# Cross attention in a decoder layer: scores as single fp32 products of the whole y and context, context loads released by the scores

## The chip, the core and the metric

The kernel runs on one core of a Trainium2 chip. The core has TensorE (PE, its weight loads shown apart as PEld), VectorE (DVE), ScalarE (ACT), GpSimd (POOL) and SyncE (SP, which here only issues DMAs). The metric is the device time of one execution in microseconds, lower is better. Three runs of the kernel before took 1274.71 to 1280.89 us, with a median of 1275.23.

## The reference

One decoder layer on x of shape (32, 64, 256): a recurrent memory, a cross attention with a context of the same shape, and a mixture of 64 experts, each followed by a residual add and a layer norm. The change is in the cross attention alone. Its reference, with x taken as (b, c, n) = (32, 64, 256), is:

```python
q = jnp.einsum('oc,bcn->bon', Wq, x)
kv = jnp.einsum('oc,bcm->bom', Wkv, context)
k, v = jnp.split(kv, 2, axis=1)          # 8 heads of 64 each
sim = jnp.einsum('bhdi,bhdj->bhij', q, k)
attn = jax.nn.softmax(sim, axis=-1)
out = jnp.einsum('bhij,bhdj->bhid', attn, v)
out = jnp.transpose(out, (0, 1, 3, 2)).reshape(b, HIDDEN, -1)
return jnp.einsum('oc,bcn->bon', Wout, out) + bout[None, :, None]
```

The channel dimension is 64 and both sequences have 256 entries, so each head of each batch has a 256 x 256 matrix of scores.

## The kernel before

The kernel does not form q and k. For each head it makes once a 64 x 64 product of Wq and Wk (MS) and of Wv and Wout (NS_). For each batch it then makes y = MS x, for all heads at once, and z = context NS_. The scores of a head are y times the context, and the output is the sum over heads of attention times z.

TensorE multiplies either in a rounded form of fp32 (the helper `r` marks an operand as it, type fp32r, one product) or in full fp32. To keep the precision with the rounded form, an operand is split in two halves, a rounded high one and the rest as the low one. So x becomes XH and XL, and the context CHI and CLO (both on GpSimd, lines 1386 to 1401), and y becomes YH (ScalarE, line 1351) and YL (DVE, line 1444). The scores are then YH CHI + YH CLO + YL CHI (lines 1293 to 1298).

The work is a software pipeline over 32 batches, written as one function `slot` for each engine, called for k = 0 to 15 for each pair of batches (`run`, line 1206). Batch q of the pair has the heads hh = 0 to 7. At even hh, TensorE does in this order: the scores of two heads, one in each half of its rows (64 channels each), into two of the four banks psS0x to psS3x; a piece of z for this batch (hh = 0 and 2) or of y for the next batch (hh = 4 and 6), all into the one bank psF; the transposes of two earlier heads (line 1316); and, in the odd slot that follows, the products of two still earlier heads with z, into psU (line 1329). DVE takes the maximum of the scores (L1458), ScalarE the exponential with its sum (L1369), DVE the reciprocal (L1475), GpSimd the multiplication (L1410), and DVE and ScalarE copy the transposes out of PSUM (L1340 and L1376). When the heads of a batch are through, DVE adds psU and the bias to x (L1468 and L1471) between the maximum and the reciprocal of the slot hh = 6; only then may TensorE begin to fill psU for the next batch (it waits on `outputs_read`).

The bank psF holds y until YL has been made from it: `y_ready`, counted up by YL, is what TensorE waits for ahead of the second piece of y and ahead of z. XX, CC and all their halves have two buffers, one for even and one for odd batches. SP loads a batch's x and context twice, into both halves of the partitions (lines 1224 to 1233), as soon as the split of the batch two before has read the buffer. The order on every engine is that of the code; nothing is planned.

Of the kernel before, what the change touches and what calls it, by code (L numbers as in the profile page):

```python
# [24 lines left out]
ACT = mybir.ActivationFunctionType  # L25
ALU = mybir.AluOpType
AX = mybir.AxisListType

P = 128
# [1091 lines left out]
NKEY = DM  # L1121


def cross_attention(nc, ctx, x1, dram, ident, norm, preload):

    sb = lambda n, s: ctx.enter_context(nc.sbuf_tensor(n, s, F32))
    sem = lambda n: ctx.enter_context(nc.semaphore(n))
    r = lambda ap: ap.bitcast(F32R)
    TURN, COPY, ADD = 4, 4, 7
    Z_AT, Y_AT, STATS = (0, 2), (4, 6), 11  # L1130
    X_SPLIT, C_SPLIT = 0, 3
    RS_ = 4
    RE, RA = 8, 8
    PAIRS = HEADS // 2
# [13 lines left out]
    CC = sb("CC", [P, 2, NKEY])  # L1148
    CHI = sb("CHI", [P, 2, NKEY])
    CLO = sb("CLO", [P, 2, NKEY])  # L1150
    YH = sb("YH", [P, 2, PAIRS, NKEY])
    YL = sb("YL", [P, 2, PAIRS, NKEY])
    Z = sb("Z", [P, 2, 2, HEADS * HD])
    E = sb("E", [P, RE, 2, NKEY])
    AT = sb("AT", [P, RA, 2, NKEY])
# [4 lines left out]
    psF = ps("psF")  # L1160
    psS = [ps(f"psS{i}x") for i in range(RS_)]
# [11 lines left out]
    x_split = sem("x_halves_ready")  # L1173
    c_split = sem("ctx_halves_ready")
    y_psum = sem("y_in_psum")
    y_hi = sem("y_hi")
    y_ready = sem("y_ready")
    z_psum = sem("z_in_psum")
    z_ready = sem("z_ready")
    sim_ready = sem("score_pairs_in_psum")  # L1180
# [19 lines left out]
    def rows(x, b2):  # L1200
        return x[64 * b2:64 * b2 + 64]

    with nc.Block() as block:
# [13 lines left out]
        @block.sync  # L1217
        def _(sp):
            sp.dma_start(WQ[:, :, :], dram["Wq"].rearrange("(c p) k -> p c k", p=P)).then_inc(w_in, 16)
            sp.dma_start(WKV[:, :, :], dram["Wkv"].rearrange("(c p) k -> p c k", p=P)).then_inc(w_in, 16)  # L1220
            sp.dma_start(WO[:, :], dram["Wout"]).then_inc(w_in, 16)
            sp.dma_start(bout[:, :], dram["bout"].rearrange("(p o) -> p o", o=1)).then_inc(w_in, 16)

            def load(it, q, wait):

                if wait:
                    sp.wait_ge(x_split, it * 2 + (q - 1))
                    sp.wait_ge(c_split, it * 2 + (q - 1))
                for half in range(2):
                    sp.dma_start(rows(XX, half)[:, q, :], rows(x1, q)[:, bass.ds(it, 1), :]  # L1230
                                 .rearrange("p i d -> p (i d)")).then_inc(x_in[q], 16)
                    sp.dma_start(rows(CC, half)[:, q, :], dram["ctx"][bass.ds(it * 2 + q, 1), :, :]
                                 .rearrange("b s d -> (b s) d")).then_inc(c_in[q], 16)
            load(0, 0, False)
            load(0, 1, False)
            preload(sp)
            with sp.Fori(1, ITER) as it:
                load(it, 0, True)
                load(it, 1, True)

        @block.tensor
        def _(pe):
            pe.wait_ge(w_in, 64)
            for i in range(4):
                mm = pe.transpose(psS[0][:, i * HD:(i + 1) * HD], WO[:, i * P:(i + 1) * P], ident[0:HD, 0:HD])
            mm.then_inc(wprep_pe, 1)
            for half in range(2):
                for h in range(HEADS):
                    a = rows(WQ, h % 2)[:, h // 2, :]
                    mm = pe.matmul(rows(psM[h % 2], half)[:, h // 2 * HD:(h // 2 + 1) * HD], a, rows(WKV, h % 2)[:, h // 2, :],  # L1250
                                   start=True, stop=True)
# [33 lines left out]
            def slot(it, k, first, last):  # L1285
                q, hh = divmod(k, 8)
                if k < 16 and hh % 2 == 0:

                    pe.wait_ge(c_split, it * 2 + (q + 1))
                    pe.wait_ge(y_ready, it * 4 + (2 * q + hh // 4 + 1))  # L1290
                    if not first or k >= RS_:
                        pe.wait_ge(exp_done, it * 16 + (k - RS_ + 2))
                    for ib in range(2):
                        for n, (y, c) in enumerate(((YH, CHI), (YH, CLO), (YL, CHI))):
                            for d in range(2):
                                mm = pe.matmul(psS[(k + d) % RS_][:, ib * NKEY:(ib + 1) * NKEY],
                                               r(rows(y, d)[:, q, hh // 2, ib * P:(ib + 1) * P]), r(rows(c, d)[:, q, :]),
                                               start=n == 0, stop=n == 2)
                    mm.then_inc(sim_ready, 1)
                t = k - TURN  # L1300
                if t % 2 == 0 and (not first or t >= 0) and t < 16:
                    pe.wait_ge(norm_done, it * 16 + (t + 2))
                    if not first or t >= 2:
                        at_wait(pe, it, t - 2)
                if k < 16 and hh % 2 == 0:
                    if hh in Z_AT:
                        z_piece(it, q, Z_AT.index(hh))
                    if hh in Y_AT and not (last and q == 1):
                        y_piece(it + q, 1 - q, Y_AT.index(hh), True)
                if t % 2 == 0 and (not first or t >= 0) and t < 16:  # L1310
                    for d in range(2):
                        for jb in range(2):
                            for ib in range(2):
                                for half in range(2):
                                    at = (4 * d + 2 * jb + ib) * HD
                                    mm = pe.transpose(psA[half][:, at:at + HD], rows(E, half)[:, (t + d) % RE, ib, jb * P:(jb + 1) * P],  # L1316
                                                      rows(ident, half)[:, half * HD:(half + 1) * HD])
                    mm.then_inc(t_psum, 1)
                a = k - ADD
                if a % 2 == 0 and (not first or a >= 0) and a < 16:  # L1320
                    at_wait(pe, it, a)
                    qa, ha = divmod(a, 8)
                    pe.wait_ge(z_ready, it * 4 + (2 * qa + 2))
                    if ha == 0 and (not first or qa >= 1):
                        pe.wait_ge(out_read, it * 2 + qa)
                    for jb in range(2):
                        for d in range(2):
                            h = ha + d
                            mm = pe.matmul(rows(psU, d)[:, :], Z[:, qa % 2, jb, h * HD:(h + 1) * HD],  # L1329
                                           AT[:, (a + d) % RA, jb, :], start=ha == 0 and jb == 0, stop=ha == 6 and jb == 1)  # L1330
                    mm.then_inc(av_done, 1)
# [11 lines left out]
        def _(act):  # L1343
# [3 lines left out]
            def y_high(it, q, p, wait):  # L1347
                act.wait_ge(y_psum, it * 4 + (2 * q + p + 1))
                if p == 0 and wait:
                    act.wait_ge(sim_ready, it * 8 + (4 * q - 4))  # L1350
                act.activation(r(YH[:, q, 2 * p:2 * p + 2, :].rearrange("p h n -> p (h n)")), psF[:, :],
                               ACT.Copy).then_inc(y_hi, 1)

            def slot(it, k, first, last):
                q, hh = divmod(k, 8)
# [27 lines left out]
        def _(pool):  # L1383
# [9 lines left out]
            def split_c(it, q, wait):  # L1393

                pool.wait_ge(c_in[q], it * 32 + 32)
                if wait:
                    pool.wait_ge(sim_ready, it * 8 + (4 * q - 4))
                    pool.wait_ge(z_psum, it * 4 + (2 * q - 2))
                pool.tensor_tensor(r(CHI[:, q, :]), CC[:, q, :], one[:, :].broadcast_to((P, NKEY)), ALU.mult).then_inc(split_own, 1)
                pool.wait_ge(split_own, it * 4 + (2 * q + 2))  # L1400
                pool.tensor_tensor(r(CLO[:, q, :]), CC[:, q, :], CHI[:, q, :], ALU.subtract).then_inc(c_split, 1)
# [18 lines left out]
        def _(dve):  # L1420
# [17 lines left out]
                lo = heads(NS_[HD:P, :], e)  # L1438
                dve.tensor_tensor(r(lo), half(psN[e][HD:P, :]), lo, ALU.subtract).then_inc(wprep, 1)

            def y_low(it, q, p):
                dve.wait_ge(y_hi, it * 4 + (2 * q + p + 1))
                part = lambda x: x[:, q, 2 * p:2 * p + 2, :].rearrange("p h n -> p (h n)")
                dve.tensor_tensor(r(part(YL)), psF[:, :], part(YH), ALU.subtract).then_inc(y_ready, 1)

            def tile_stats(i):

                dve.wait_ge(out_read, i * 2 + 2)
# [3 lines left out]
            def slot(it, k, first, last):  # L1452
                q, hh = divmod(k, 8)
                if k == STATS and not first:
                    tile_stats(it - 1)
                if k < 16:
                    dve.wait_ge(sim_ready, it * 8 + (k // 2 + 1))
                    dve.tensor_reduce(NM[:, k % RE, :], psS[k % RS_][:, :].rearrange("p (i j) -> p i j", i=2), AX.X,  # L1458
                                      ALU.max, negate=True).then_inc(max_ready, 1)
                    if hh - 1 in Y_AT and not (last and q == 1):  # L1460
                        y_low(it + q, 1 - q, Y_AT.index(hh - 1))
                a = k - (ADD + 7)
                if a in (0, 8) or (a in (-8, -16) and not first):
                    qb = a // 8
# [12 lines left out]
                if t % 2 == 0 and (not first or t >= 0) and t < 16:  # L1477
                    if not first or t >= RA:
                        dve.wait_ge(av_done, it * 8 + (t - RA) // 2 + 1)
                    turn_out(dve, it, t, 0, at_dve, dve.tensor_copy)  # L1480
            for p in range(2):
                y_low(0, 0, p)
            run(dve, slot, ADD + 1)
            tile_stats(ITER - 1)

# [555 lines left out]
```

## Time and profile before

| what | value |
|---|---|
| median of three runs | 1275.23 us |
| the profiled execution | 1273.98 us |
| its span in the trace | 1271.8 us |
| mean granted TensorE clock | 0.867 |
| TensorE busy, share of the span | 1069.4 us, 84% |
| VectorE busy | 782.1 us, 61% |
| GpSimd busy | 615.9 us, 48% |
| ScalarE busy | 573.0 us, 45% |
| DMA | 27.19 MB, mean 21 GB/s |

A time given for an instruction is how long it ran in the profiled execution. "Idle before" is how long its engine had nothing to do ahead of it, and the name behind the arrow is what it waited for. TensorE's records of products overlap, since a product starts while the one before it still drains, so the distance from start to start tells the pace. A full fp32 product appears as two records. In the granted clock, 1.00 is 2.4 GHz and 0.50 is 1.2 GHz. The cross attention lies between 434 and about 884 us, its steady part between about 477 and 859 us.

### The profile page before, as it was taken

The page shows a single profiled execution, that of the slowest core. Times are in us where ns is not written, and L with a number is a line of the kernel's source. Part 1 is how long each engine was busy: PE and PEld are TensorE (multiplying, and loading weights), DVE is VectorE, ACT ScalarE, POOL GpSimd, SP SyncE. Part 2 cuts the span into 40 slices and gives each one's busy share as a digit, 9 for nine tenths or more (in the row PEclk, how much of TensorE's full clock was granted, in tenths as well). Part 3 has the DMA queues.
Part 4 walks back from the last instruction along what each step waited for, and adds up shares of the span by engine and source line. Part 5 has one row for each costly group of instructions (what it writes and reads, how often), then busy time and mean ns, then how long its engine had stood idle before and what let it go on. Part 6 is the DMA issues. An engine that isn't in the chain of part 4 may idle for free. (4 is left out here: it accounts for less than half of the span.)

```text
span 1271.8 us, 30523 instructions
## 1 busy us (share of the span) xinstructions
PE 1069.4 (84%) x11096; PEld 804.2 (63%) x11096; DVE 782.1 (61%) x1769; ACT 573.0 (45%) x1695; POOL 615.9 (48%) x781
## 2 busy tenths in 40 slices
PE   5993788888775289999999999999719999999993
PEld 3451566667654266666666666666618888888883
DVE  1368665446555667787787777777564454444445
ACT  1442111111111178888888888888502222222222
POOL 2232977667561158777777777786456000000000
PEclk8976676857755689999999999999659999999997
DMA  3002000000103140000000000000900000000001
GB/s 99 1 1 2 2 2 2 3 2 3 68 2 104 46 122 19 17 25 17 17 24 18 17 23 19 17 17 2 99 0 1 1 1 1 1 0 0 1 1 66
DMA packets 64701, 27.19 MB, mean 21 GB/s; under 512 B 45425, under 2 KB 64177, under 8 KB 64241
## 3 DMA queue, kind: packets, MB, share of 16 engines
q1 hardware_dynamic: 64624, 26.13, 9.6%
q8 instruction: 53, 0.87, 0.3%
q14 instruction: 24, 0.19, 0.1%
HBM read 19.80 MB, written 2.12 MB: 17 GB/s over the span
## 5 line engine op out<-in xcount | busy, mean ns | idle before, releaser
L1410 POOL TENSOR_TENSOR E<-E,RI 128x512 f32<-128x512 f32 x256 | 263.6, 1040 | 100.2 <-DVE RI L1475 99.8
L1329 PE MATMUL psU<-AT,Z 128*64 128x256 f32 x1024 | 138.6, 391 | 6.9 <-DVE x L1471 6.0
L1980 DVE TENSOR_TENSOR up_early<-up_early,e 128x512 f32<-128x512 f32 (+1 forms) x68 | 46.8, 688 | 155.6 <-PE e L1894 147.5
L1947 ACT ACTIVATE up_early<-e 128x512 f32<-128x512 f32 (+1 forms) x68 | 40.6, 598 | 214.6 <-PE e L1894 214.6
L1502 POOL MEMSET ln3eps<- 128x1 f32 x1 | 0.1, 98 | 276.8 <-POOLq L1870 276.8
L1340 DVE COPY AT<-psA 128x512 f32<-128x512 f32 x128 | 88.5, 692 | 59.6 <-PE psA L1316 57.3
L1910 PE MATMUL e<-down_parts,HH 128*128 128x256 f32 (+1 forms) x544 | 108.9, 283 | 0.7 <-DVE HL L1959 0.7
L1894 PE MATMUL e<-XTH,UH 128*128 128x512 f32 (+1 forms) x256 | 101.1, 395 | 1.7 <-PEq L1649 1.6
L1894 PE MATMUL e<-XTH,UL 128*128 128x512 f32 (+1 forms) x256 | 100.3, 392 | 0.0
L1894 PE MATMUL e<-XTL,UH 128*128 128x512 f32 (+1 forms) x256 | 99.7, 389 | 0.0
L1316 PEld LDWEIGHTS psA<-ident,E 64*128 64x128 f32 x2048 | 73.5, 138 | 32.9 <-issue 22.7
L1910 PEld LDWEIGHTS e<-down_parts,HH 128*128 128x128 f32 (+1 forms) x544 | 89.1, 191 | 4.6 <-issue 1.1
L1316 PE MATMUL psA<-ident,E 64*128 64x64 f32 x2048 | 90.9, 228 | 0.9 <-POOL E L1410 0.8
L1329 PEld LDWEIGHTS psU<-AT,Z 128*64 128x64 f32 x1024 | 64.8, 136 | 33.8 <-issue 10.3
L753 PE MATMUL psE<-sqr,ones 128*128 128x32 f32 x128 | 34.8, 361 | 51.9 <-DVE sqr L851 51.8
L1910 PE MATMUL e<-down_parts,HL 128*128 128x256 f32 (+1 forms) x272 | 76.9, 283 | 0.0
L1376 ACT ACTIVATE AT<-psA 128x512 f32<-128x512 f32 x128 | 76.1, 594 | 1.7 <-PE psA L1316 1.7
L753 PEld LDWEIGHTS psE<-sqr,ones 128*128 128x128 f32 x128 | 27.6, 266 | 73.4 <-DVE sqr L851 68.4
L792 ACT ACTIVATE psE<-psE 128x32 f32<-128x32 f32 x64 | 11.6, 182 | 130.6 <-PE psE L753 130.6
L1369 ACT ACTIVATE E<-psS2x,NM 128x256 f32<-128x256 f32 x128 | 59.5, 470 | 22.7 <-DVE NM L1458 22.7
L1369 ACT ACTIVATE E<-psS3x,NM 128x256 f32<-128x256 f32 x128 | 59.5, 469 | 17.3 <-DVE NM L1458 17.3
L1369 ACT ACTIVATE E<-psS0x,NM 128x256 f32<-128x256 f32 x128 | 59.5, 469 | 16.5 <-DVE NM L1458 16.5
(340 smaller groups left out, 3258.2 us busy)
## 6 DMA issues: line engine op xcount, KB each, us to landing
x_tok<-in_x_dram SPq DMA_DIRECT2D x2, 2048.0 KB, 8.3
XX<-x SPq DMA_DIRECT2D x64, 64.0 KB, 2.0
CC<-in_ctx_dram SPq DMA_DIRECT2D x64, 64.0 KB, 2.2
up_late<-in_L_ffn_w_up_dram SPq DMA_DIRECT2D x6, 512.0 KB, 8.4
F<-path_weights_rows SPq DMA_DIRECT2D x2, 1024.0 KB, 6.1
down<-in_L_ffn_w_down_dram SPq DMA_DIRECT2D x1, 2048.0 KB, 8.7
out_dram<-x SPq DMA_DIRECT2D x4, 512.0 KB, 4.2
neural_weights<-path_weights_rows SPq DMA_DIRECT2D x1, 1024.0 KB, 4.8
```

Source lines behind the costliest of these rows:

```text
L753: pe.matmul(psE[:, 0:NB], ones[:, :], sqr[:, :], start=True, stop=True).then_inc(err_ready, 1)
L792: act.activation(SUR, psE[:, 0:NB], ACT.Sigmoid, scale=1.0 / (1.0 + 1e-6)).then_inc(sur_ready, 1)
L1316: mm = pe.transpose(psA[half][:, at:at + HD], rows(E, half)[:, (t + d) % RE, ib, jb * P:(jb + 1) * P], rows(ident, half)[:, half * HD:(hal ...
L1329: mm = pe.matmul(rows(psU, d)[:, :], Z[:, qa % 2, jb, h * HD:(h + 1) * HD], AT[:, (a + d) % RA, jb, :], start=ha == 0 and jb == 0, stop=ha ...
L1340: copy(to, psA[half][:, :].rearrange("p (x i) -> p x i", i=HD)).then_inc(engine_sem, 1)
L1369: ex = act.activation(E[:, k % RE, ib, :], psS[k % RS_][:, ib * NKEY:(ib + 1) * NKEY], ACT.Exp, bias=NM[:, k % RE, ib:ib + 1], accum_out=R ...
L1376: turn_out(act, it, t, 1, at_act, lambda o, i: act.activation(o, i, ACT.Copy))
L1410: pool.tensor_tensor(E[:, k % RE, :, :], E[:, k % RE, :, :], RI[:, k % RE, :].unsqueeze(2).broadcast_to((P, 2, NKEY)), ALU.mult).then_inc( ...
L1894: mm = pe.matmul(bk[2 * (c % 2) + v][:, :], r(a), r(b), start=n == 0, stop=n == 3 * KD - 1)
L1910: mm = pe.matmul(bk[6 + i // 2][:, i % 2 * DM:(i % 2 + 1) * DM], r(h[0:rows(c), c % 3, i * P:(i + 1) * P]), r(down_part(w, c)), start=c == ...
L1947: act.activation(SG[0:rows(c), c % 2, :], bk[2 * (c % 2)][P - rows(c):P, :], ACT.Silu).then_inc(sg_ok, 1)
L1980: dve.tensor_tensor(h, SG[0:rows(c), c % 2, :], bk[2 * (c % 2) + (c < NC)][0:rows(c), :], ALU.mult)\
```

## The change

- The scores (line 1293 after) are full fp32 products of Y and CC, one product where there were three on halves. Both ib halves and both heads stay: four instructions in place of twelve.
- YH and YL become one buffer Y. ScalarE copies psF into it and counts up `y_ready` itself. DVE's `y_low` and the semaphore `y_hi` are gone.
- CHI and CLO are still made, for z. GpSimd's wait for the scores ahead of them is gone, since the scores no longer read them.
- The scores read CC itself. SP therefore waits, ahead of the loads of a batch, for the scores of the batch two before (`sim_ready`) in place of its split (`c_split`).

```diff
-    YH = sb("YH", [P, 2, PAIRS, NKEY])
-    YL = sb("YL", [P, 2, PAIRS, NKEY])
+    Y = sb("Y", [P, 2, PAIRS, NKEY])
...
                 if wait:
                     sp.wait_ge(x_split, it * 2 + (q - 1))
-                    sp.wait_ge(c_split, it * 2 + (q - 1))
+                    sp.wait_ge(sim_ready, it * 8 + (4 * q - 4))
...
                     for ib in range(2):
-                        for n, (y, c) in enumerate(((YH, CHI), (YH, CLO), (YL, CHI))):
-                            for d in range(2):
-                                mm = pe.matmul(psS[(k + d) % RS_][:, ib * NKEY:(ib + 1) * NKEY],
-                                               r(rows(y, d)[:, q, hh // 2, ib * P:(ib + 1) * P]), r(rows(c, d)[:, q, :]),
-                                               start=n == 0, stop=n == 2)
+                        for d in range(2):
+                            mm = pe.matmul(psS[(k + d) % RS_][:, ib * NKEY:(ib + 1) * NKEY],
+                                           rows(Y, d)[:, q, hh // 2, ib * P:(ib + 1) * P], rows(CC, d)[:, q, :],
+                                           start=True, stop=True)
                     mm.then_inc(sim_ready, 1)
...
-                act.activation(r(YH[:, q, 2 * p:2 * p + 2, :].rearrange("p h n -> p (h n)")), psF[:, :],
-                               ACT.Copy).then_inc(y_hi, 1)
+                act.activation(Y[:, q, 2 * p:2 * p + 2, :].rearrange("p h n -> p (h n)"), psF[:, :],
+                               ACT.Copy).then_inc(y_ready, 1)
...
                 pool.wait_ge(c_in[q], it * 32 + 32)
                 if wait:
-                    pool.wait_ge(sim_ready, it * 8 + (4 * q - 4))
                     pool.wait_ge(z_psum, it * 4 + (2 * q - 2))
...
-            def y_low(it, q, p):
-                dve.wait_ge(y_hi, it * 4 + (2 * q + p + 1))
-                part = lambda x: x[:, q, 2 * p:2 * p + 2, :].rearrange("p h n -> p (h n)")
-                dve.tensor_tensor(r(part(YL)), psF[:, :], part(YH), ALU.subtract).then_inc(y_ready, 1)
...
-                    if hh - 1 in Y_AT and not (last and q == 1):
-                        y_low(it + q, 1 - q, Y_AT.index(hh - 1))
...
-            for p in range(2):
-                y_low(0, 0, p)
```

On TensorE, the score block of one slot stands in the order of before as these twelve instructions (psS2x and psS3x are the banks of the two heads; the waits are named in brackets):

```order
L1296 MATMUL psS2x<-CHI,YH 128x256 [waits exponentials_ready,y_ready,ctx_halves_ready]
L1296 MATMUL psS3x<-CHI,YH 128x256
L1296 MATMUL psS2x<-CLO,YH 128x256
L1296 MATMUL psS3x<-CLO,YH 128x256
L1296 MATMUL psS2x<-CHI,YL 128x256
L1296 MATMUL psS3x<-CHI,YL 128x256
L1296 MATMUL psS2x<-CHI,YH 128x256
L1296 MATMUL psS3x<-CHI,YH 128x256
L1296 MATMUL psS2x<-CLO,YH 128x256
L1296 MATMUL psS3x<-CLO,YH 128x256
L1296 MATMUL psS2x<-CHI,YL 128x256
L1296 MATMUL psS3x<-CHI,YL 128x256
```

In the changed kernel the block of the slot hh = 6 has four, and behind them stand, as before, the second piece of y, the transposes and the products with z, the first of which waits for the residual add (`outputs_read`):

```order
L1293 MATMUL psS2x<-CC,Y 128x256 [waits exponentials_ready]
L1293 MATMUL psS3x<-CC,Y 128x256
L1293 MATMUL psS2x<-CC,Y 128x256
L1293 MATMUL psS3x<-CC,Y 128x256
L1195 REGISTER_ALU [waits attention_ready]
L1266 REGISTER_ALU [waits turned_by_act,turned_by_dve]
L1269 MATMUL psF<-XH,MS 128x256 [waits y_ready]
L1269 MATMUL psF<-XL,MS 128x256
L1269 MATMUL psF<-XH,MS 128x256
L1269 MATMUL psF<-XL,MS 128x256
L1313 MATMUL psA<-ident,E 128x64 x16
L1326 MATMUL psU<-AT,Z 64x256 [waits z_ready,outputs_read,turned_by_act,turned_by_dve]
```

The block is a third as long in instructions; the order behind it has not moved.

On DVE, in the slots k = 5 to 7 of a batch, before (RI is the reciprocal, AT the copy of the transposes, x the residual add):

```order
L1458 TENSOR_REDUCE NM<-psS1x 128x2 [waits score_pairs_in_psum]
L1444 TENSOR_TENSOR YL<-psF,YH 128x512 [waits y_hi]
L1475 RECIPROCAL RI<-RS 128x2 [waits exponentials_ready]
L1458 TENSOR_REDUCE NM<-psS2x 128x2 [waits score_pairs_in_psum]
L1468 SCALAR_TENSOR_TENSOR x<-psU,bout,x 64x256 [waits pairs_of_heads_added]
L1471 TENSOR_TENSOR x<-x,psU 64x256 [waits outputs_half_read]
L1475 RECIPROCAL RI<-RS 128x2 [waits exponentials_ready]
L1340 COPY AT<-psA 128x8x64 [waits attention_turned,pairs_of_heads_added]
L1458 TENSOR_REDUCE NM<-psS3x 128x2 [waits score_pairs_in_psum]
L1444 TENSOR_TENSOR YL<-psF,YH 128x512 [waits y_hi]
L1475 RECIPROCAL RI<-RS 128x2 [waits exponentials_ready]
```

and in the changed kernel:

```order
L1449 TENSOR_REDUCE NM<-psS1x 128x2 [waits score_pairs_in_psum]
L1464 RECIPROCAL RI<-RS 128x2 [waits exponentials_ready]
L1449 TENSOR_REDUCE NM<-psS2x 128x2 [waits score_pairs_in_psum]
L1457 SCALAR_TENSOR_TENSOR x<-psU,bout,x 64x256 [waits pairs_of_heads_added]
L1460 TENSOR_TENSOR x<-x,psU 64x256 [waits outputs_half_read]
L1464 RECIPROCAL RI<-RS 128x2 [waits exponentials_ready]
L1337 COPY AT<-psA 128x8x64 [waits attention_turned,pairs_of_heads_added]
L1449 TENSOR_REDUCE NM<-psS3x 128x2 [waits score_pairs_in_psum]
L1464 RECIPROCAL RI<-RS 128x2 [waits exponentials_ready]
```

The two subtractions YL have gone, and everything else keeps its place; the residual add still stands behind the maximum of psS2x.

On SP, the loads of one batch inside the loop, before:

```order
L1230 ISA [waits ctx_halves_ready,x_halves_ready]
L1230 DMA XX<-x 64x256
L1232 ISA
L1232 DMA CC<-in_ctx_dram 64x256
L1230 DMA XX<-x 64x256
L1232 DMA CC<-in_ctx_dram 64x256
```

and in the changed kernel:

```order
L1226 ISA [waits x_halves_ready]
L1228 ISA [waits score_pairs_in_psum]
L1228 DMA XX<-x 64x256
L1230 ISA
L1230 DMA CC<-in_ctx_dram 64x256
L1228 DMA XX<-x 64x256
L1230 DMA CC<-in_ctx_dram 64x256
```

The four transfers stand in the same order behind a wait for other semaphores.

## Rows read from the trace of the kernel before

**Rows 1.** Windows: busy time of each engine (instructions), granted clock, DMA share, GB/s

```profile
412.30:416.00 3.70, 3.70 (x27) 3.49 (x27) 0.00 (x0) 0.00 (x0) 0.00 (x0) 1.00 0.02 4
...
439.30:441.90 2.60, 2.60 (x66) 2.41 (x64) 0.76 (x2) 0.38 (x1) 2.13 (x4) 0.50 0.41 101
...
477.00:859.00 382.00, 364.92 (x4348) 252.39 (x4347) 299.88 (x682) 331.21 (x1116) 299.81 (x335) 1.00 0.07 19
```

**Rows 2.** Waits, 477 to 859 us: total us, times, longest

```profile
PE psF L1271 <- DVE YL L1444: 11.1, 28, 0.5
...
PEld psF L1282 <- DVE YL L1444: 6.0, 27, 0.2
...
PE psU L1329 <- DVE x L1471: 4.7, 14, 0.3
```

**Rows 3.** Order in time, TensorE: start, us, instruction, idle before

```profile
701.82 0.38 PE L1296 MATMUL psS0x<-CHI,YH 64*128 64x256 f32 x1
...
702.73 0.39 PE L1271 MATMUL psF<-XH,MS 128*128 128x256 f32 x1
...
704.03 1.08 PE L1329 MATMUL psU<-AT,Z 128*64 128x256 f32 x8
...
705.05 0.38 PE L1296 MATMUL psS2x<-CHI,YH 64*128 64x256 f32 x1
...
706.34 0.38 PE L1271 MATMUL psF<-XH,MS 128*128 128x256 f32 x1 [0.32 <-DVE YL L1444]
...
708.06 1.08 PE L1329 MATMUL psU<-AT,Z 128*64 128x256 f32 x8 [0.34 <-DVE x L1471]
...
709.08 0.38 PE L1296 MATMUL psS0x<-CHI,YH 64*128 64x256 f32 x1
...
710.09 0.50 PE L1282 MATMUL psF<-NS_,CHI 128*128 128x512 f32 x1
...
718.86 0.38 PE L1296 MATMUL psS2x<-CHI,YH 64*128 64x256 f32 x1
...
721.75 1.08 PE L1329 MATMUL psU<-AT,Z 128*64 128x256 f32 x8
...
722.76 0.38 PE L1296 MATMUL psS0x<-CHI,YH 64*128 64x256 f32 x1
```

**Rows 4.** Order in time, memory stage; then groups of weight loads, 477 to 859 us

```profile
412.32 1.97 PE L1011 MATMUL psB<-Wo,KQ 128*128 128x256 f32 x8
...
414.13 1.84 PE L1003 MATMUL psB<-ones,W 128*128 128x1 f32 x16
...
L1329 PEld LDWEIGHTS psU<-AT,Z 128*64 128x64 f32 x889 | 56.3, 136 | 28.7 <-issue 8.5
...
L1296 PEld LDWEIGHTS psS2x<-CLO,YH 64*128 64x128 f32 x112 | 20.8, 186 | 0.0
```

**Rows 5.** Order in time, preparation of the attention weights

```profile
439.65 0.31 PE L1250 MATMUL psF<-WKV,WQ 64*64 64x64 f32 x1
...
439.66 0.31 PE L1250 MATMUL psS1x<-WKV,WQ 64*64 64x64 f32 x1
...
439.76 0.31 PE L1250 MATMUL psF<-WKV,WQ 64*64 64x64 f32 x1
```

**Rows 6.** Order in time, DVE and ScalarE

```profile
704.96 0.61 ACT L1351 ACTIVATE YH<-psF 128x512 fp32r<-128x512 f32 x1
...
706.28 0.67 DVE L1458 TENSOR_REDUCE NM<-psS2x 128x2 f32<-128x512 f32 x1
...
720.09 0.67 DVE L1458 TENSOR_REDUCE NM<-psS2x 128x2 f32<-128x512 f32 x1
```

**Rows 7.** Order in time, SP and GpSimd, around the loads; then the page's landing times

```profile
706.35 0.51 SPq L1230 DMA_DIRECT2D XX<-x  x1
...
712.18 0.61 POOL L1389 TENSOR_TENSOR XH<-XX,one 128x256 fp32r<-128x256 f32 x1
...
XX<-x SPq DMA_DIRECT2D x64, 64.0 KB, 2.0
```

More of the change, by code:

```diff
@@ L1175, in cross_attention @@
     y_psum = sem("y_in_psum")
-    y_hi = sem("y_hi")
     y_ready = sem("y_ready")
```

## The prediction

> **What bounds the kernel now.** I read the page first, then the busy times over windows, the waits, and the order in time of one batch. The change touches only the cross attention, 449 to about 884 us. In the 382 us of its steady part the windows show TensorE busy 364.9, ScalarE 331.2, DVE 299.9 and GpSimd 299.8, all at the full granted clock [rows 1]. So TensorE sets the pace and every other engine has room. The waits say what is left of TensorE's idle time: 11.1 us behind YL at the y products, with 6.0 us more at the weight loads of z, and 4.7 us behind the residual add at L1471 [rows 2].
>
> One batch in time shows where each of them falls [rows 3]. I name a "slot" the stretch from one score block to the next, two heads; there are four to a batch (hh = 0, 2, 4, 6). In the slot hh=4 the score block runs from 701.82 to 702.73, 0.91 us; y and the transposes take 1.30 until 704.03; the products with V take 1.02 until 705.05. That is 3.23 us without a gap. In the slot hh=6 TensorE stands still twice: the second half of y starts at 706.34 and not at 705.05 + 0.91 = 705.96, since psF is still read by YL, and the products with V start at 708.06 and not at 706.34 + 1.30 = 707.64, since they wait for the residual add of the batch before. This slot lasts 4.03 us here and 3.90 in the next batch (718.86 to 722.76). In the slot hh=0, z starts 1.01 after the scores instead of 0.91: again YL.
>
> **The score block.** It had six pairs of products on rounded halves; it gets two pairs of full fp32 products. The nearest row is the block with V: four fp32 products of 256 columns, two at a time side by side, which the profile shows as eight records, 1.02 us from start to next start [rows 3]. Eight such records with 128 weight columns, not side by side, take 1.81 us in the memory stage, at the same full clock [rows 1, 4]; each record is thus about 0.213 us of streaming, and four pairs are 0.85 plus entry and exit. Do two fp32 products in the two row groups run beside each other at all? In the preparation, psF and psS1x are filled from different row groups, with the same column group, in the same precision: their records start 0.01 apart and the next pair 0.10 to 0.11 later, at half clock, where one record alone streams 2 x 64 columns in 0.107 us [rows 1, 5]. So they do. The block with V loads 64 weight columns, the scores 128: loads last 136 ns and 186 ns on average [rows 4], and the first load of a block is exposed. I add some 0.03 of the difference of 0.05: the new block is 1.02 + 0.03 = 1.05 us, **+0.14 a slot**. Lower bound 1.02 (+0.11), upper bound 1.10 (+0.19), if the load of every second record also shows.
>
> Two rules of the Trainium skill bear on this. The page "FP8 and Floating Point Precision", section TensorE Precision Notes, has true fp32 as four passes through the array. The two records of 0.213 us a product agree (2 x 512 cycles at 2.4 GHz). Counted purely in passes it is eight against six, +0.21 a slot; the rows say less, since the old block needs 0.91 for 0.64 of streaming. The page "TensorE: Matmul & The Clock Gate", section Weight-path perf modes — Fast Weight Load (FWL) and DoubleRow, gives the fast load only to weights that are not fp32. This speaks against the change.
>
> The trace bounds that load: sixteen fp32 products of one column with 128 weight columns take 1.84 us with entry and exit, 0.115 each at most [rows 4]. It hides behind 0.213 of streaming.
>
> **YL and its wait.** 64 subtractions leave DVE, which is no bound. The first half of Y is then ready when ScalarE ends at 704.96 + 0.61 = 705.57, and the score block of the slot hh=6 would end at 705.05 + 1.05 = 706.10. So the wait before the second half of y goes. In hh=0 the 0.10 before z goes too.
>
> What is late next in hh=6? The products with V, which wait for L1471. That add follows in DVE's order the maximum of this slot's scores. DVE starts that maximum 1.23 us after the slot's score block (706.28 - 705.05; 720.09 - 718.86), and V's products start 1.78 and 1.66 after it [rows 3, 6]. With YL gone, DVE waits for the scores only. By the block with V, results are out 1.08 after its first start; with the longer load and the wake-up I take 1.15. V's products then start 1.15 + 1.78 = 2.93 (or 2.81) after the score block, against 3.01 (2.89) now: 0.08 earlier. TensorE would be free for them at 1.05 + 1.30 = 2.35. So of 0.38 to 0.55 us of wait at y, nearly all comes back as a wait one block later, and this slot's longer score block is hidden in it as well.
>
> **The context loads.** SP now holds the four transfers of batch b+2 until the last scores of batch b are issued, some 706.2; now it has issued the second XX, of batch b+3, at 706.35. One issue takes 0.51; for two with their gaps I take 1.3, and a transfer lands 2.0 after its issue [rows 7]: 706.2 + 1.3 + 2.0 = 709.5. The split that needs it starts at 712.18. It costs nothing with 2.7 us of slack. The CC copy, issued after it, is first split three slots on. Behind SP's wait stand only the loads of the following batch. For batches 2 and 3, SP comes from the expert weights' loads at 452.93 anyway. The waits taken from GpSimd and ScalarE were long met.
>
> **The sum.** Per batch: three slots x 0.14 = +0.42; z's wait -0.10; slot hh=6 -0.08; together +0.24 us. Times 32 batches: +7.7 us. The first blocks run at half clock, where the block grows by some 0.3 each for four blocks, and two long YL waits there shrink by about 0.6 each: nothing. The profiled execution took 1273.98 us around its span of 1271.8; 1273.98 + 7.7 = 1281.7. The median of before is 1275.23, 1.25 above that; I put the forecast between 1281.7 and 1282.9: **1282 us**.
>
> **Rivals.**
> 1. *Eight passes for six* (the page's count above as a mechanism): the block costs +0.21, 1.12 us, since the old one's overheads recur in full. 3 x 0.21 - 0.10 - 0.01 = +0.52 a batch, +17 us: 1291. For it: the old pace is near streaming (0.12 a pair against 0.107). Against it: the 1.02 of the block with V. 0.13.
> 2. *Faster, the whole YL wait comes back.* If DVE, freed of 0.69 us, got the residual add done within 2.35 us of the score block, hh=6 would be 1.05 + 1.30 + 1.02 = 3.37, 0.53 to 0.66 less than now: 0.42 - 0.10 - 0.60 = -0.28 a batch, -9 us: 1265. It decides where the add stops waiting for the maximum of the same slot; DVE's order speaks against it. 0.08.
> 3. *No measurable change:* the block is as short as V's (1.02, +0.11) and the maximum starts 0.04 earlier: 3 x 0.11 - 0.10 - 0.12 = +0.11, +4 us: 1278. Nothing excludes it. 0.22.
> 4. *The fp32 row pairs run one after the other:* 8 x 0.213 + 0.2 = 1.9, +1.0 in three slots and about +0.7 in hh=6: +3.6 a batch, 1390. Rows 5 speak against it. 0.04.
> 5. *The loads come late:* the second XX would have to land over 2.7 us later than worked out, and holds GpSimd by the excess, 1 us a batch for each us: 1290 at a lateness of 2.9 or so. 0.03.
>
> **How the numbers follow.** The forecast's own case has 0.50, with its band 1279 to 1286 from the two ends of the block. 0.5% of the median, 6.4 us, is what can be told from no change: below 1268.9 is faster, above 1281.6 slower. Faster is rival 2: 0.08. Slower: rivals 1, 4, 5 (0.20) and a bit over half of the forecast's case (0.29): 0.49. The rest, 0.43, is within. Eight in ten lie from 1273 (between rivals 2 and 3) to 1293 (beyond rival 1).
>
> **What would show it.** Right: score block 1.05 us from start to the next product's start, twice two records per product; no wait of psF on Y; the wait of V's products behind L1471 grown from about 5 us to some 15 us; DVE's maximum in hh=6 1.15 after the scores; 45 us less of DVE; no wait of GpSimd for XX or CC. Wrong: a block under 1.0 or over 1.1, a slot hh=6 under 3.7, or a new wait at XH or CHI on a DMA.

## The result, and the profile after

Over six runs the changed kernel takes 1287.75 us (median; 1283.94 to 1291.0), the kernel before 1275.57. The ratio is 1.0081, with a 95% interval of 1.0059 to 1.0104. The change costs 7.5 to 13.3 us. The forecast was 1282 us, slower, with a range of 1273 to 1293.

The profiled execution has a span of 1286.8 us, 15.0 more than before. Not all of that is the change. The first load of the attention's weights is issued at 438.9 us in place of 434.0, so 4.9 us lie in the memory stage, which did not change; in the other eight kernels of this study it stands anywhere from 434.6 to 438.4. From that load to the start of the last residual add (892.5 us before, 907.5 after), the attention takes 468.6 us in place of 458.5. That is +10.1 us, and it agrees with the ratio.

The page of the changed kernel: first the busy time, then the 40 slices of TensorE and DVE.

```profile
span 1286.8 us, 29351 instructions
...
PE 1087.2 (84%) x10584; PEld 795.6 (62%) x10584; DVE 745.0 (58%) x1705; ACT 573.4 (45%) x1695; POOL 616.4 (48%) x781
...
PE   5993777889875299999999999999709999999993
...
DVE  1367665445556656666666666667564444444445
```

DVE has lost 37 us of work, TensorE has gained 18. The kernel has become slower by less than that, since part of the gain fell into time in which TensorE had waited. The windows and the waits of the steady part, which answer to [rows 1, 2], follow. The windows are for 477 to 859 us, the waits for 477 to 869, since the same 28 batches take 10 us longer:

```profile
477.00:859.00 382.00, 369.61 (x3802) 236.92 (x3800) 260.62 (x610) 323.04 (x1087) 291.55 (x325) 1.00 0.07 19
```

```profile
PE psU L1326 <- DVE x L1460: 10.5, 28, 0.5
...
PE psF L1269 <- issue: 2.1, 13, 0.2
```

The waits for YL are gone. In their place TensorE waits 10.5 us for the residual add, where it was 4.7 [rows 2]; over 477 to 859 us alone it is 9.9.

One slot hh = 6 of an even batch and the block after it, in order of time on TensorE (start, duration, instruction), answer to [rows 3]:

```profile
715.39 0.48 PE L1293 MATMUL psS2x<-CC,Y 64*128 64x256 f32 x1
715.39 0.48 PE L1293 MATMUL psS3x<-CC,Y 64*128 64x256 f32 x1
715.71 0.38 PE L1293 MATMUL psS2x<-CC,Y 64*128 64x256 f32 x1
...
715.92 0.38 PE L1293 MATMUL psS2x<-CC,Y 64*128 64x256 f32 x1
...
716.14 0.38 PE L1293 MATMUL psS2x<-CC,Y 64*128 64x256 f32 x1
...
716.45 0.39 PE L1269 MATMUL psF<-XH,MS 128*128 128x256 f32 x1
...
718.37 1.08 PE L1326 MATMUL psU<-AT,Z 128*64 128x256 f32 x8 [0.55 <-DVE x L1460]
719.39 0.48 PE L1293 MATMUL psS0x<-CC,Y 64*128 64x256 f32 x1
```

In the even batch the two heads' products start together (715.39 both). Each product has two records, and the four pairs of records follow each other in steps of 0.32, 0.21 and 0.22 us, with 0.31 from the last to the next product: the block takes 1.06 us. The second half of y follows it at once. Then the products with V (those with z, into psU) wait 0.55 us. In the odd batches the second half of y does not follow at once. There it starts 1.30 us after the block's start, and the products with V wait 0.19:

```profile
729.53 0.48 PE L1293 MATMUL psS2x<-CC,Y 64*128 64x256 f32 x1
...
730.83 0.38 PE L1269 MATMUL psF<-XH,MS 128*128 128x256 f32 x1 [0.17 <-issue]
...
732.39 1.08 PE L1326 MATMUL psU<-AT,Z 128*64 128x256 f32 x8 [0.19 <-DVE x L1460]
```

DVE in the stretch of the even batch, answering to [rows 6]:

```profile
716.57 0.69 DVE L1449 TENSOR_REDUCE NM<-psS2x 128x2 f32<-128x512 f32 x1 [0.66 <-PE psS3x L1293]
717.29 0.48 DVE L1457 SCALAR_TENSOR_TENSOR x<-psU,bout,x 64x256 f32 x1
717.80 0.42 DVE L1460 TENSOR_TENSOR x<-x,psU 64x256 f32 x1
```

DVE is idle for 0.66 us until the scores are there. It starts the maximum 1.18 after the score block, and the add stands behind it.

For all runs I read the length of each slot as the distance from one score block's first product to the next one's. Medians over the steady batches, in us; the first number is for even, the second for odd batches where they differ. In hh = 6 of the changed kernel the two instructions of the add start 0.72 and 1.23 us after the maximum in the even batch shown, and 0.60 and 1.10 in the next. The code writes the add to the other half of the partitions there; no run tests whether this is the cause.

| kernel | hh=0 | hh=2 | hh=4 | hh=6 | a batch, mean | attention |
|---|---|---|---|---|---|---|
| before | 3.30 / 3.33 | 3.23 | 3.23 | 4.03 / 3.90 | 13.73 | 458.5 |
| after | 3.38 | 3.38 | 3.39 | 4.00 / 3.87 | 14.09 | 468.6 |
| before, loads late | 3.30 / 3.33 | 3.23 | 3.23 | 4.03 / 3.90 | 13.73 | 457.8 |
| before, no YL | 3.23 | 3.23 | 3.23 | 3.84 / 3.78 | 13.49 | 449.6 |
| after, YL kept | 3.38 | 3.38 | 3.39 | 4.03 / 3.90 | 14.11 | 470.9 |
| before, add first | 4.17 / 4.51 | 3.23 | 3.23 | 3.62 / 3.83 | 14.52 | 481.9 |
| after, add first | 3.38 | 3.38 | 3.39 | 3.39 / 3.61 | 13.65 | 454.7 |
| after, YL kept, add first | 4.37 / 4.51 | 3.38 | 3.39 | 3.62 | 14.82 | 491.7 |
| after, add first, split later | 3.38 | 3.38 | 3.39 | 3.39 | 13.53 | 451.0 |
| before, one product | 2.75 | 3.08 | 2.92 / 3.15 | 3.75 / 3.85 | 12.66 | 424.9 |

### The profile page after: what moved, and what is told of

Read it like the earlier page. It is cut to its first block and busy times, and to the rows that moved or that the text cites. A ratio compares the mean times of both kernels' runs of the same rounds, so it can differ in the third digit from the quotient of the medians.

```text
span 1286.8 us, 29351 instructions
## 1 busy us (share of the span) xinstructions
PE 1087.2 (84%) x10584; PEld 795.6 (62%) x10584; DVE 745.0 (58%) x1705; ACT 573.4 (45%) x1695; POOL 616.4 (48%) x781
## 5 line engine op out<-in xcount | busy, mean ns | idle before, releaser
L1293 PE MATMUL psS1x<-CC,Y 64*128 64x256 f32 x256 | 73.1, 406 | 0.0
L1293 PE MATMUL psS0x<-CC,Y 64*128 64x256 f32 x256 | 73.1, 406 | 0.0
L1293 PE MATMUL psS2x<-CC,Y 64*128 64x256 f32 x256 | 72.6, 404 | 0.0
L1293 PE MATMUL psS3x<-CC,Y 64*128 64x256 f32 x256 | 72.6, 404 | 0.0
```

## The experiments

The theory after the result: the longer score block costs 0.15 to 0.16 us in three slots of a batch, and in one of them it covers a wait of 0.08 for YL. In the fourth TensorE waits for the residual add in any case, so neither the longer block nor YL's removal moves that slot much. The rivals: the late loads cost part of it; YL's removal gave back what its wait rows say; something other than the add holds the slot hh = 6.

GpSimd's wait for the scores, which the change also takes out, was not tested alone. In the steady part of the kernel before, GpSimd's only waits are for the reciprocals (78.3 us).

**The loads alone.** To the kernel before, the new wait of SP is added:

```diff
                     sp.wait_ge(c_split, it * 2 + (q - 1))
+                    sp.wait_ge(sim_ready, it * 8 + (4 * q - 4))
```

> The kernel before with the loads of x and context also waiting for the scores of the batch two before, as in the changed kernel; nothing else moved. It shows the late loads alone. Theory: no effect, since the second XX lands about 2.5 us before its split starts: the time of before within 0.3%, about 1275, slots of 3.31, 3.23, 3.23 and 3.90/4.03 us as before, and no wait of GpSimd for XX or CC. Rival (part of the slowdown of 0.8% is the late loads): +3 us or more, with such a wait.

Measured: 1276.92 us, ratio 1.0003 (0.9992 to 1.0015), every slot as before, and the wait for YL at the same size:

```profile
PE psF L1272 <- DVE YL L1445: 11.2, 28, 0.5
```

The late loads cost nothing. In the changed kernel itself, SP issues the second XX after the scores of hh = 6, and GpSimd splits it 4.5 us later:

```profile
717.90 0.60 SPq L1228 DMA_DIRECT2D XX<-x  x1
```

```profile
722.41 0.61 POOL L1386 TENSOR_TENSOR XH<-XX,one 128x256 fp32r<-128x256 f32 x1
```

With 2.0 us to landing that leaves 2.5 us. No wait of GpSimd on a DMA is among the waits of the steady part.

**YL's removal alone, with the old score block.** The third product takes YH in place of YL, so the scores lack y's low half, and ScalarE releases psF:

```diff
-                        for n, (y, c) in enumerate(((YH, CHI), (YH, CLO), (YL, CHI))):
+                        for n, (y, c) in enumerate(((YH, CHI), (YH, CLO), (YH, CHI))):
...
-                               ACT.Copy).then_inc(y_hi, 1)
+                               ACT.Copy).then_inc(y_ready, 1)
...
-                    if hh - 1 in Y_AT and not (last and q == 1):
-                        y_low(it + q, 1 - q, Y_AT.index(hh - 1))
...
```

> The kernel before with the score block as long as it was (six pairs of rounded products), but without YL: the third product of each pair takes YH in its place (a wrong score, same work), and ScalarE releases psF. It shows the removal of YL alone. Theory (the wait comes back one block later): z in hh=0 starts 0.10 earlier, the maximum of hh=6 starts about 1.04 after the scores in place of 1.23, so the products with V 0.19 earlier; -0.29 a batch, -9 us, and -1 at the start: 1265; the wait of TensorE for the add grows from 5 to about 14 us. Rival (the whole YL wait comes back as time): -0.7 a batch, -22 us: 1253. Rival (YL cost nothing): 1275.

Measured: 1267.89 us, ratio 0.9940 (0.9918 to 0.9962), -0.24 a batch. Both rivals fall: of some 17 us in the wait rows for YL, 5 to 10 us came back. The maximum of hh = 6 starts 1.02 us after the scores, as the theory had it (1.04). But its row was wrong in one point, as the wait for the add did not grow:

```profile
PE psF L1271 <- POOL E L1410: 6.7, 14, 0.5
...
PE psU L1329 <- DVE x L1469: 4.4, 14, 0.3
```

In every second batch a third wait decides: the second half of y stands in TensorE's order behind the wait for GpSimd's multiplications of heads 2 and 3, and in GpSimd's order the split of the context stands between them. TensorE, then GpSimd:

```profile
715.81 0.38 PE L1296 MATMUL psS2x<-CHI,YH 64*128 64x256 f32 x1
...
717.26 0.38 PE L1271 MATMUL psF<-XH,MS 128*128 128x256 f32 x1 [0.48 <-POOL E L1410]
```

```profile
714.51 0.61 POOL L1399 TENSOR_TENSOR CHI<-CC,one 128x256 fp32r<-128x256 f32 x1
715.20 0.73 POOL L1401 TENSOR_TENSOR CLO<-CC,CHI 128x256 fp32r<-128x256 f32 x1
715.89 2.04 POOL L1410 TENSOR_TENSOR E<-E,RI 128x512 f32<-128x512 f32 x2
```

This wait was there before too, under YL's name. In the odd batches of the kernel before, the second half of y also starts 1.45 us after the scores (here 1.46, from 718.86 in [rows 3]). YL of an even and of that odd batch, and then y:

```profile
705.60 0.69 DVE L1444 TENSOR_TENSOR YL<-psF,YH 128x512 fp32r<-128x512 f32 x1
...
719.41 0.69 DVE L1444 TENSOR_TENSOR YL<-psF,YH 128x512 fp32r<-128x512 f32 x1
...
720.32 0.38 PE L1271 MATMUL psF<-XH,MS 128*128 128x256 f32 x1 [0.48 <-DVE YL L1444]
```

So the 6.7 us for GpSimd here are the odd batches' part of the 11.1 us that [rows 2] put down to YL. YL ends 1.24 us after the start of the scores in both batches. In the even batch y starts 0.05 after that end (706.34 in [rows 3]), in the odd one 0.22, and taking YL out moved nothing at this y.

**The fp32 scores alone, YL kept.** In the changed kernel DVE still makes YL from psF and Y, no one reads it, and it releases psF:

```diff
-                               ACT.Copy).then_inc(y_ready, 1)
+                               ACT.Copy).then_inc(y_hi, 1)
...
+                    if hh - 1 in Y_AT and not (last and q == 1):
+                        y_low(it + q, 1 - q, Y_AT.index(hh - 1))
...
```

> The changed kernel with YL still made on DVE (no one reads it) and psF released by it, as before: fp32 scores alone. Theory: in hh=0 YL ends about 0.95 after the score block's start, before the block of 1.06 is over, so it costs nothing there; in hh=6 the maximum starts at 1.23 in place of 1.18 after the scores: +0.05 a batch, +1.6 us, and +1.4 at the start: about 1290 to 1291. Rival: the removal of YL in the changed kernel is worth the 17 us of its wait rows: about 1304. Between them, the rival of my prediction's step (0.18 a batch for YL's removal) gives +5.8: 1294.

Measured: 1286.22 us, ratio 1.0086 (1.0065 to 1.0108), where the changed kernel has 1.0081. The times don't tell the two apart. The trace does, a little: the slot hh = 6 is 0.03 longer, some 0.8 us in 32 batches, and the attention 2.3 us longer, the rest of it at the start. So the removal of YL is worth 5 to 10 us behind a score block of 0.91 us, and nearly nothing behind one of 1.06: there z waits for the longer block anyway, and the maximum of hh = 6 for its own scores. It starts 1.23 us after them with YL and 1.18 without, where behind the short block it was 1.23 and 1.02. The wait for the add has grown with YL kept too:

```profile
PE psU L1328 <- DVE x L1469: 7.5, 27, 0.3
```

**The add ahead of the maximum, in both kernels.** On DVE the residual add of the slot hh = 6 is moved ahead of the maximum (in the kernel before, the lines that make YL stay right behind the maximum):

```diff
+                a = k - (ADD + 7)
+                if a in (0, 8) or (a in (-8, -16) and not first):
+                    ...
                 if k < 16:
                     dve.wait_ge(sim_ready, it * 8 + (k // 2 + 1))
                     dve.tensor_reduce(NM[:, k % RE, :], psS[k % RS_][:, :].rearrange("p (i j) -> p i j", i=2), AX.X,
                                       ALU.max, negate=True).then_inc(max_ready, 1)
-                a = k - (ADD + 7)
-                if a in (0, 8) or (a in (-8, -16) and not first):
-                    ...
```

> The changed kernel, with the residual add (two DVE instructions a batch) moved ahead of the maximum of the slot hh=6. Theory: since YL has gone, the products with V of this slot wait only for this add behind the maximum (start 2.98 and 2.86 us after the score block, where TensorE is free at 1.06 + 1.30 = 2.36). Ahead of the maximum the add ends about 1.1 after the score block's start, so the wait goes and the slot takes 1.06 + 1.30 + 1.02 = 3.38 in place of 4.00 and 3.87: -0.55 a batch, -18 us, about 1270, and TensorE shows no wait for the add. Rival: the wait comes back elsewhere (the maximum is late by 1.0 us and with it exponential, reciprocal, multiplication and transposes): at most -5 us, about 1283, with a new wait of TensorE for GpSimd or for the exponentials.

> The kernel before, with the same move of the residual add. Theory: the wait for the add in the slot hh=6 goes (0.14 and 0.41 us of it there), but the wait of the second half of y for YL stays (0.38 to 0.55), since psF is read by YL until then: about -0.28 a batch, -9 us, 1266. Rival: the add was only the shadow of the y wait and nothing is won: 1275. If the theory holds for both, the moved add is worth about twice as much in the changed kernel, as YL's wait was the other half.

Measured: in the changed kernel 1273.82 us, ratio to before 0.9982 (0.9967 to 0.9997), so 1.0% below the changed kernel and some 4 us short of the expected gain. In the kernel before 1297.69 us, ratio 1.0179 (1.0154 to 1.0204): slower, the second expectation missed by 32 us.

In the changed kernel the wait for the add is gone from the list of waits. In even batches the slot takes 3.39 us, where the sum gave 3.38, in odd ones 3.61. In the kernel before, the slot hh = 6 did become shorter, but hh = 0 grew by 0.9 to 1.2. One such passage, DVE, ScalarE and TensorE:

```profile
705.04 0.38 PE L1296 MATMUL psS2x<-CHI,YH 64*128 64x256 f32 x1
...
705.59 0.69 DVE L1444 TENSOR_TENSOR YL<-psF,YH 128x512 fp32r<-128x512 f32 x1
...
706.27 0.46 DVE L1462 SCALAR_TENSOR_TENSOR x<-psU,bout,x 64x256 f32 x1
...
707.21 0.69 DVE L1468 TENSOR_REDUCE NM<-psS2x 128x2 f32<-128x512 f32 x1
...
707.94 0.48 ACT L1369 ACTIVATE E<-psS2x,NM 128x256 f32<-128x256 f32 x1 [1.39 <-DVE NM L1468]
...
709.33 0.60 ACT L1351 ACTIVATE YH<-psF 128x512 fp32r<-128x512 f32 x1
...
709.97 0.69 DVE L1444 TENSOR_TENSOR YL<-psF,YH 128x512 fp32r<-128x512 f32 x1 [0.64 <-ACT YH L1351]
...
710.72 0.50 PE L1282 MATMUL psF<-NS_,CHI 128*128 128x512 f32 x1 [0.86 <-DVE YL L1444]
```

YL (0.69) and then the add (0.94) stand ahead of the maximum. It starts at 707.21, 2.17 us after the score block at 705.04, not 1.23. ScalarE is idle for 1.39 us. Its copy of psF comes in its order behind those exponentials, YL behind the copy, and z, which needs psF, behind YL.

**Which of the two differences decides that, YL or the block?** The changed kernel with YL kept and the add moved:

> The changed kernel with YL still made on DVE and releasing psF, and with the residual add ahead of the maximum. The same move of the add made the changed kernel 1% faster and the kernel before 1.8% slower; this tells which difference decides, YL or the score block. Theory: YL. The add of 1.0 us then stands behind YL, the maximum of hh=6 starts about 2.2 after the scores and not 1.2, ScalarE's exponentials, its copy of y and then YL are late by as much, and z in hh=0 waits for psF: slots hh=0 of 4.2 to 4.5 us as with the add moved in the kernel before, some +0.5 to +0.8 a batch against 14.11: 1300 to 1310. Rival: the score block of 1.06 hides it: at or under the 1286 of the kernel with YL kept.

Measured: 1307.56 us, ratio 1.0246 (1.0226 to 1.0265); slots hh = 0 of 4.37 and 4.51 us, as expected.

```profile
PE psF L1282 <- DVE YL L1442: 25.6, 26, 1.1
```

YL decides. With the block of 1.06 us and YL, the moved add costs 21 us; without YL it wins 14.

**The last 0.23 us.** In the changed kernel with the add moved, the odd slot hh = 6 has 3.61 us:

```profile
720.79 0.48 PE L1293 MATMUL psS2x<-CC,Y 64*128 64x256 f32 x1
...
722.08 0.38 PE L1269 MATMUL psF<-XH,MS 128*128 128x256 f32 x1 [0.15 <-issue]
```

The second half of y starts 1.29 after the scores, though psF is free. It did so in the odd batches of the changed kernel too (1.30), where the wait for the add hid it. One number is changed:

```diff
-    X_SPLIT, C_SPLIT = 0, 3
+    X_SPLIT, C_SPLIT = 0, 4
```

> The changed kernel with the residual add ahead of the maximum, and GpSimd's split of the context one head later (ahead of the multiplication of head 4, not 3). With the add moved alone, every second slot hh=6 takes 3.61 in place of 3.39 us, and in it the second half of y starts 1.29 after the score block, not 1.06. Theory: y waits there for GpSimd's multiplications of heads 2 and 3, between which the split stands; behind them the split delays no one: 3.39 in all batches, -0.11 a batch, -3.6 us against the add moved alone: 1270, and under the kernel before by 0.4%. Rival: the multiplications are late because of the batch statistics on DVE in every second batch, and the place of the split does not matter: 1274.

Measured: 1269.97 us, ratio to before 0.9940 (0.9925 to 0.9954). All slots hh = 6 are 3.39 us, so the place of the split was what held y back. TensorE no longer stands still in the steady part:

```profile
477.00:859.00 382.00, 382.00 (x3954) 243.99 (x3954) 271.31 (x635) 333.15 (x1130) 304.65 (x340) 1.00 0.07 20
```

This version leaves nothing of the computation out and beats the kernel before by 0.5 to 0.8% and the changed one by 1.4%.

**How much TensorE work is worth.** The kernel before without YL, and with the first of the three products alone; the scores lack the other two terms:

```diff
-                        for n, (y, c) in enumerate(((YH, CHI), (YH, CLO), (YL, CHI))):
+                        for n, (y, c) in enumerate(((YH, CHI),)):
...
```

> The kernel before without YL and with two products a slot (YH by CHI in each bank's halves) in place of six pairs: scores only of rounded precision, the other two terms are left out. It takes 0.47 us of TensorE's work out of every slot and asks what the next bound is. Theory: ScalarE, which works 3.0 us a slot, then sets it: slots of about 3.05 where TensorE alone would need 2.77, hh=6 of about 3.6 behind the residual add; about 12.8 a batch against 13.49, -23 us against 1267.9: 1245. Rival (TensorE stays the bound, all of the work comes back): 3 x 0.47 a batch, -45 us: 1222. Rival (something else held the slots at 3.23): 1268.

Measured: 1242.20 us, ratio 0.9724 (0.9709 to 0.9740). The 0.47 us less in each slot bring 0.48 in hh = 0, 0.15 in hh = 2, 0.08 to 0.31 in hh = 4 and next to nothing in hh = 6: 0.83 of 1.88 us a batch. ScalarE is busy 348 of 382 us, and TensorE's longest waits now name it and GpSimd's multiplications; no run tells apart what each of the two holds back:

```profile
477.00:859.00 382.00, 336.48 (x3756) 213.48 (x3758) 294.90 (x680) 348.13 (x1205) 322.46 (x358) 1.00 0.07 19
```

```profile
PEld psF L1271 <- ACT YH L1351: 33.1, 28, 1.2
...
PE psF L1271 <- POOL E L1410: 28.2, 29, 1.0
```

The theory's 1245 was near, though GpSimd was not in it. Both other answers, 1222 and 1268, are out.

## Why the prediction was right, and where it was off

The direction and the range held, and so did the main step, the wait at y that comes back as a wait for the residual add. Two smaller steps did not, and the size was too small: the sum of +0.24 us a batch was +0.36 (13.73 to 14.09), 7.7 us against 10.1 in the trace.

- **The score block.** Predicted 1.05 us, +0.14; measured 1.06, +0.15 to +0.16. It is 0.04 longer than the block with V, where I had put 0.03: the first step is 0.32 and the last 0.31, for 0.213 of streaming each. Pairs run beside each other, as rows 5 said, and the later loads hide: the steps of 0.21 and 0.22 are the 0.213 of streaming. So rival 1, whose block was 1.12, is out, and so is rival 4. The Trainium skill's four passes for true fp32 ("FP8 and Floating Point Precision", TensorE Precision Notes) agree with the records: two a product, 0.22 us apart, 2 x 256 columns each. What the Trainium skill's rule, that the fast load is for types other than fp32 ("TensorE: Matmul & The Clock Gate", Weight-path perf modes — Fast Weight Load (FWL) and DoubleRow), might have cost is not seen at this size: the middle steps of the block, 0.21 and 0.22 us, show streaming alone.
- **z in hh = 0.** Predicted 0.10 less wait, so a slot of +0.04. Measured 3.31 to 3.38, +0.07; the wait had been 0.07 in even and 0.10 in odd batches. The step was named wrongly. With YL kept the slot has the same 3.38: it is the longer block that covers YL there, not YL's removal that frees z.
- **The wait at y.** Predicted to go, with y behind the block of 1.05. In even batches it went (y at 1.06). In odd ones y still starts at 1.30, since it also waits for GpSimd's multiplications, as the moved split shows. The prediction had read the whole of that wait as YL's, 0.55 us in the odd batch, and there GpSimd came last. It cost nothing only because the add came later still; with the add moved it cost 0.23.
- **The slot hh = 6.** The mechanism, the wait at y coming back as a wait for the residual add, is shown by the rows and by the moved add. The size, -0.08, was -0.03. The maximum started 1.18 after the block, not 1.15, and the products with V 1.80 and 1.68 after it, not 1.78 and 1.66. This is the term that failed: two estimates of a few hundredths, on one path, both too low. The wait for the add grew to 10.5 us, not to 15, mostly because the late y leaves 0.19 of it in odd batches and not 0.46.
- **The start.** Predicted nothing, measured some -1 us: the attention's +10.1 is 31 or 32 x 0.36 less that. The first score block starts 14.3 us after the first load in place of 15.1. It is 15.2 with YL kept and 14.2 in the kernel before without YL, so this part is YL's.
- **The loads** cost nothing, with 2.5 us of slack against the 2.7 worked out. Rival 5 is out.
- **Rival 2**, the whole YL wait coming back, could not happen in this order of DVE. It did come back once the add was moved ahead: the slot hh = 6 then took 3.39 in even batches, as rival 2 had it, and with the split moved in all. The batch was 13.65 and 13.53, not its 13.45, as the blocks cost more.
- **Rival 3**, no measurable change, lies below the interval's lower end of +7.5 us, with the +4 that it gave.
- **DVE's 45 us less** were 37. Its large instructions start 0.60 us apart where they last 0.68 to 0.69, so the durations of 64 of them add up to more than the engine's busy time.

## What to carry to other kernels

The wait that the profile names ends last, but the next one may end a few tenths later. Before counting a removed wait as a gain, work out, for the slot in which it stands, when each other condition of the same engine is met; here of 0.38 to 0.55 us of wait 0.03 were left. The name can also be wrong where two conditions are met within 0.2 us: in the odd batches the wait under YL's name stayed in full when YL was taken out. And an order of instructions is good or bad only together with what else stands in that queue: the same move of the residual add gave -1.0% where DVE was idle ahead of the maximum, and +1.8% where YL stood there too. When a change empties a queue, look again at the order in it.

## What the runs showed that I had not expected

- The move of one DVE instruction pair by one place, which I forecast as a gain of 9 us, cost 23 us in the kernel before. Through ScalarE's copy and YL it came back on TensorE in the next slot, as a wait on psF, 0.86 us in the passage shown.
- Four full fp32 products, two at a time in the two row groups, are only 0.15 us slower than twelve rounded ones in six pairs (1.06 against 0.91). The rounded pairs follow each other at 0.115 to 0.12 us, where half the step of a full fp32 record is 0.107. A block pays about 0.1 us at its entry and 0.1 at its exit, in either precision.
